# Edge counts summed on GpSimd from finished sections, with contiguous pair one-hots and narrower sections

## What was changed

The plane of edge counts goes, with its one-hots and matmuls. GpSimd instead adds up the 25 tiles of each finished section, and what it leaves is a count for each source partition; the hidden layer sums it over the partitions with a matmul of ones. One-hots of pairs whose window is 12 or more columns are made by four tensor_scalars, one for each chunk, contiguous in the column, instead of one tensor_tensor with the chunks interleaved. The sections are 204 to 270 columns wide, 3193 in all, instead of 13 times 272 (3536). The gathered groups of the first round come behind the first section instead of behind the last. The core of the diff:

```diff
-SEC_COLS = 272
+SEC_COLS = (268, 252, 270, 247, 238, 267, 240, 261, 221, 230, 243, 252, 204)
+MOST_COLS = max(SEC_COLS)
...
-PLANES = N_TILES + 1
+TALL_WIN = 12
+FIRST_BUILT = 1
...
-        adj_mem = sb("adj_mem", [P, 2 * PLANES * SEC_COLS])
-        adj = [adj_mem[:, b * PLANES * SEC_COLS:(b + 1) * PLANES * SEC_COLS].rearrange("p (t d) -> p t d", d=SEC_COLS) for b in range(2)]
+        adj_mem = sb("adj_mem", [P, 2, N_TILES * MOST_COLS])
+        adj = [adj_mem[:, k % 2, 0:N_TILES * cols].rearrange("p (t d) -> p t d", d=cols) for k, cols in enumerate(SEC_COLS)]
...
-        iota_wide = h_cols[:, 1, 1200:1200 + 2 * N_TILES * A_WIN].bitcast(fp16).rearrange("p (c j) -> p c j", j=GROUP)
+        tile_sum = h_cols[:, 1, 800:800 + 6 * MOST_COLS]
+        iota_wide = h_cols[:, 1, 2500:2500 + 2 * N_TILES * TALL_WIN].bitcast(fp16).rearrange("p (c j) -> p c j", j=GROUP)
...
-                    def inverses(q):
+                    def totals(q):
                         t, n = QUADS[q]
-                        pe.wait_ge(capped_z.sem, capped_z.at(q + 1))
                         if q >= 2:
-                            pe.wait_ge(m_ready.sem, m_ready.at(q - 1))
-                        nc.tensor.matmul(ps[6 + q % 2][:, 0:n * P], ones[:, :], h_cols[:, 1, t * P:(t + n) * P], start=True, stop=True
+                            pe.wait_ge(capped_z.sem, capped_z.at(q - 1))
+                        nc.tensor.matmul(ps[6 + q % 2][:, 0:n * P], ones[:, :], agg[:, 1, t * P:(t + n) * P], start=True, stop=True
...
+                        cols = slice(t * P, (t + n) * P)
+                        dve.wait_ge(z_made.sem, z_made.at(q + 1))
+                        nc.vector.tensor_scalar(agg[:, 1, cols], ps[6 + q % 2][:, 0:n * P], 1.0, None, ALU.max).then_inc(capped_z.sem, 1)
+                        dve.wait_ge(capped_z.sem, capped_z.at(q + 1))
+                        link(nc.vector.reciprocal(agg[:, 1, cols], agg[:, 1, cols]), chain_v, dve)
+                        nc.vector.tensor_tensor(m_cols[:, cols], agg[:, 0, cols], agg[:, 1, cols], ALU.mult).then_inc(m_ready.sem, 1)
...
+        def own_inverses(dve):
+
+            for q, (t, n) in enumerate(QUADS):
+                eye = ident[:, :].rearrange("p (o c) -> p o c", o=1).broadcast_to([P, n, P])
+                own = h_cols[:, 1, 0:n * P].rearrange("p (t c) -> p t c", c=P)
+                link(nc.vector.tensor_tensor(own, agg[:, 1, t * P:(t + n) * P].rearrange("p (t c) -> p t c", c=P), eye, ALU.mult), chain_v, dve)
+                link(nc.vector.tensor_reduce(inv_count[:, t:t + n], own, AX.X, ALU.add), chain_v, dve)
...
         part_wide = [m_cols[:, 2 * pair_size + b * GROUP * D // 2:2 * pair_size + (b + 1) * GROUP * D // 2].bitcast(bf16)
                      .rearrange("p (q j) -> p q j", j=GROUP) for b in range(2)]
 
+        def load_pieces(pos):
+
+            at = SPLIT * SEC_COLS[ORDER[pos - 2]] // SEC_COLS[ORDER[pos]]
+            return (0, at), (at, N_TILES)
...
                     for u in range(UNITS):
                         unit = g * UNITS + u
-                        bank = ADJ[unit % 4]
                         if unit >= 4:
                             pe.wait_ge(adj_added.sem, unit - 3)
                         for j in range(u * UNIT_CHUNKS, (u + 1) * UNIT_CHUNKS):
-                            nc.tensor.matmul(bank[:, 0:N_TILES * w], part_wide[g % 2][:, :, j], pair_wide[g % 2][:, 0:N_TILES * w, j],
-                                             start=(j % UNIT_CHUNKS == 0), stop=(j % UNIT_CHUNKS == UNIT_CHUNKS - 1))
-                        for j in range(u * UNIT_CHUNKS, (u + 1) * UNIT_CHUNKS):
-                            last = nc.tensor.matmul(bank[:, N_TILES * w:PLANES * w], ones_b[:, :], dst_hot[:, g % 2, 0:w, j],
+                            pairs = pair_hot[g % 2][:, j, 0:N_TILES * w] if w >= TALL_WIN else pair_wide[g % 2][:, 0:N_TILES * w, j]
+                            last = nc.tensor.matmul(ADJ[unit % 4][:, 0:N_TILES * w], part_wide[g % 2][:, :, j], pairs,
                                                     start=(j % UNIT_CHUNKS == 0), stop=(j % UNIT_CHUNKS == UNIT_CHUNKS - 1))
                         last.then_inc(adj_made.sem, 1)
...
-                hot(dst_hot[:, b, 0:w, :], dst_16, w)
                 hot(part_wide[b], part_16, P)
-                hot(pair_wide[b][:, 0:N_TILES * w, :], pair_16, N_TILES * w).then_inc(pairs_ready.sem, 1)
+                if w >= TALL_WIN:
+                    for j in range(GROUP):
+                        last = nc.vector.tensor_scalar(pair_hot[b][:, j, 0:N_TILES * w], iota_pair[:, 0:N_TILES * w],
+                                                       a_pair[:, g * GROUP + j:g * GROUP + j + 1], None, ALU.is_equal)
+                else:
+                    last = hot(pair_wide[b][:, 0:N_TILES * w, :], pair_16, N_TILES * w)
+                last.then_inc(pairs_ready.sem, 1)
...
-                    into = adj[section % 2][:, :, bass.ds(column, w)]
-                    nc.vector.tensor_tensor(into, into, ADJ[unit % 4][:, 0:PLANES * w].rearrange("p (t w) -> p t w", w=w), ALU.add
+                    into = adj[section][:, :, bass.ds(column, w)]
+                    nc.vector.tensor_tensor(into, into, ADJ[unit % 4][:, 0:N_TILES * w].rearrange("p (t w) -> p t w", w=w), ALU.add
                                             ).then_inc(adj_added.sem, 1)
...
-                dve.load([sec_columns[k % 2]], sec_col_i[0:1, g0 * UNITS:g0 * UNITS + 1])
-                column = dve.snap(sec_columns[k % 2], min_val=0, max_val=AGG - SEC_COLS)
-                dve.wait_ge(adj_added.sem, (g0 + n) * UNITS)
-                if k:
-                    dve.wait_ge(counts_added.sem, k)
-                into = agg[:, 1, bass.ds(column, SEC_COLS)]
-                nc.vector.tensor_tensor(into, into, adj[k % 2][:, N_TILES, :], ALU.add).then_inc(counts_added.sem, 1)
                 if k:
                     add_product(dve, 0, k - 1, k - 1)
-            add_product(dve, 0, SECTIONS - 1, SECTIONS - 1)
-            dve.wait_ge(counts_added.sem, SECTIONS)
-            dve.wait_ge(product_added.sem, SECTIONS)
+            if k == SECTIONS - 1:
+                add_product(dve, 0, SECTIONS - 1, SECTIONS - 1)
+                dve.wait_ge(product_added.sem, SECTIONS)
+
+        def build_counts(pool):
+
+            total = [0]
+
+            def then(ins):
+                total[0] += 1
+                ins.then_inc(chain_g.sem, 1)
+                pool.wait_ge(chain_g.sem, chain_g.at(total[0]))
+
+            for k, cols in enumerate(SEC_COLS):
+                pool.wait_ge(adj_added.sem, section_end(k) * UNITS)
+                flat, part = adj_mem[:, k % 2, 0:N_TILES * cols], tile_sum[:, 0:6 * cols]
+                then(nc.gpsimd.tensor_tensor(part, flat[:, 0:6 * cols], flat[:, 6 * cols:12 * cols], ALU.add))
+                then(nc.gpsimd.tensor_tensor(part, part, flat[:, 12 * cols:18 * cols], ALU.add))
+                then(nc.gpsimd.tensor_tensor(part, part, flat[:, 18 * cols:24 * cols], ALU.add))
+                then(nc.gpsimd.tensor_tensor(part[:, 0:cols], part[:, 0:cols], flat[:, 24 * cols:25 * cols], ALU.add))
+                pool.sem_inc(tiles_read.sem, 1)
+                then(nc.gpsimd.tensor_tensor(part[:, 0:3 * cols], part[:, 0:3 * cols], part[:, 3 * cols:6 * cols], ALU.add))
+                then(nc.gpsimd.tensor_tensor(part[:, 0:cols], part[:, 0:cols], part[:, cols:2 * cols], ALU.add))
+                then(nc.gpsimd.tensor_tensor(part[:, 0:cols], part[:, 0:cols], part[:, 2 * cols:3 * cols], ALU.add))
+                pool.load([count_column], sec_col_i[0:1, k:k + 1])
+                column = pool.snap(count_column, min_val=0, max_val=AGG - MOST_COLS)
+                into = agg[:, 1, bass.ds(column, cols)]
+                then(nc.gpsimd.tensor_tensor(into, into, part[:, 0:cols], ALU.add))
...
+                act.wait_ge(tiles_read.sem, k + 1)
                 act.wait_ge(product_made.sem, 2 * k + 1)
-                zero(act, k % 2, 0, SPLIT)
+                zero(act, k % 2, 0, SPLIT * SEC_COLS[k])
                 act.wait_ge(product_made.sem, 2 * k + 2)
-                act.wait_ge(counts_added.sem, k + 1)
-                zero(act, k % 2, SPLIT, PLANES).then_inc(adj_cleared.sem, 1)
+                zero(act, k % 2, SPLIT * SEC_COLS[k], N_TILES * SEC_COLS[k]).then_inc(adj_cleared.sem, 1)
...
+                    if counts:
+                        pool.wait_ge(gathers_summed.sem, 1)
+                        build_counts(pool)
...
-                        sums(s, onehot[:, s % 2, :, :], (ones_b, onehot_b[:, s % 2, :, :]), SUMS[s % 2], scattered)
+                        sums(s, onehot[:, s % 2, :, :], (ident_b, onehot_b[:, s % 2, :, :]), SUMS[s % 2], scattered)
...
-                        build_tensor(pe)
+                        build_tensor(pe, range(FIRST_BUILT))
...
+                    if counts:
+                        build_tensor(pe, range(FIRST_BUILT, SECTIONS))
...
-                        build_scalar(act)
```

(115 more changed lines are left out.)

9 lines of the change are left out of this document (5 added, 4 removed).

## The computation

```python
def _sage_conv(x, edge_index, Wl, bl, Wr):
    src, dst = (edge_index[0], edge_index[1])
    n = x.shape[0]
    agg = jax.ops.segment_sum(x[src], dst, num_segments=n)
    cnt = jax.ops.segment_sum(jnp.ones((src.shape[0],), x.dtype), dst, num_segments=n)
    mean = agg / jnp.maximum(cnt, 1.0)[:, None]
    return mean @ Wl + bl + x @ Wr
...
h = jnp.maximum(_layernorm(x, axis=-1), 0.0)
x = x + _L0_gnn_ref(h, edge_index, ...)   # two _sage_conv, batch norm and relu between
h = jnp.maximum(_layernorm(x, axis=-1), 0.0)
x = x + _L1_gnn_ref(h, edge_index, edge_weight, edge_attr_50, ...)
h = jnp.maximum(_layernorm(x, axis=-1), 0.0)
x = x + _L2_gnn_ref(h, ..., edge_index, edge_type_8)
h = jnp.maximum(_layernorm(x, axis=-1), 0.0)
x = x + _L3_gnn_ref(h, ..., edge_weight, src, dst)
```

## The kernel as it stood

| what | value |
|---|---|
| median of three runs | 4149.33 us |
| the profiled execution, its span | 4151.72 us, 4150.0 us |
| TensorE matmul busy | 2924.0 us (70%) |
| VectorE busy | 2029.3 us (49%) |
| ScalarE busy | 1239.1 us (30%) |
| GpSimd busy | 2332.8 us (56%) |
| DMA moved | 373.59 MB, mean 90 GB/s |

### Its profile

One profiled execution on the slowest core, in us unless ns is written; L12 is line 12 of the kernel. 1 busy time (PEld: TensorE's weight loads), 2 busy tenths in 40 slices (PEclk: granted clock), 3 DMA queues, 4 the chain that ended last, 5 costly groups with the idle time before them and its releaser, 6 DMA issues. The chain is left out here.

```text
span 4150.0 us, 59303 instructions
## 1 busy us (share of the span) xinstructions
PE 2924.0 (70%) x14241; PEld 2181.4 (53%) x14241; DVE 2029.3 (49%) x6532; ACT 1239.1 (30%) x3060; POOL 2332.8 (56%) x2448
## 2 busy tenths in 40 slices
PE   2799989888888888876555556556655655555598
PEld 1455558666666666654444555444443434333376
DVE  7888742366666666663333333343343444444412
ACT  1012220222222222243333333433343444444310
POOL 3000000177777777735777777775577777777610
PEclk9999989878787778786555555566766666667698
DMA  3122207322222222223222222223322233322165
GB/s 84 68 102 102 101 24 276 131 74 72 74 72 72 74 72 72 74 91 102 53 52 53 52 86 52 86 52 122 113 86 85 56 93 93 100 86 85 45 225 187
DMA packets 130355, 373.59 MB, mean 90 GB/s; under 512 B 45057, under 2 KB 65384, under 8 KB 121794
## 3 DMA queue, kind: packets, MB, share of 16 engines
q0 software_dynamic: 76800, 157.44, 14.8%
q1 hardware_dynamic: 53442, 214.80, 14.1%
HBM read 261.10 MB, written 110.97 MB: 90 GB/s over the span
## 5 line engine op out<-in xcount | busy, mean ns | idle before, releaser
L1134 POOL DMA_INDIRECT rows<-rel_table,cur_idx x1568 | 1499.9, 957 | 604.0 <-issue 455.9
L1190 PE MATMUL ps<-onehot,rows 128*128 128x64 f32 x4800 | 927.4, 359 | 893.2 <-DMA rows<-rel_table,cur_idx 741.8
L1190 PEld LDWEIGHTS ps<-onehot,rows 128*128 128x128 f32 x4800 | 853.0, 267 | 1062.6 <-issue 769.4
L1296 ACT ACTIVATE h_cols<-m_cols,agg 128x128 bf16<-128x128 bf16 x2304 | 691.6, 387 | 1166.3 <-DVE m_cols L1411 1166.3
L1134 POOL DMA_INDIRECT rows<-table,cur_idx x832 | 793.7, 954 | 344.3 <-issue 235.3
L1379 DVE TENSOR_TENSOR agg<-agg,ps 128x64 f32 (+1 forms) x600 | 133.7, 223 | 920.7 <-PE ps L1190 905.1
L1222 PE MATMUL ps<-m_cols,h_cols 128*128 128x100 bf16 (+10 forms) x2304 | 473.6, 382 | 117.9 <-ACT h_cols L1296 117.8
L954 PE MATMUL ps<-adj_mem,h_rows 128*128 128x272 f32 x1950 | 492.1, 407 | 0.9 <-DVE adj_mem L1024 0.9
L1222 PEld LDWEIGHTS ps<-m_cols,h_cols 128*128 128x128 bf16 x2304 | 263.1, 130 | 281.2 <-issue 160.8
L954 PEld LDWEIGHTS ps<-adj_mem,h_rows 128*128 128x128 f32 x1950 | 371.5, 195 | 72.5 <-DVE adj_mem L1024 1.0
L1184 PE MATMUL ps<-sq_w,adj_mem 128*128 128x128 f32 x1584 | 407.0, 396 | 0.0
(11 more groups left out here) (197 smaller groups left out, 2536.3 us busy)
## 6 DMA issues: line engine op xcount, KB each, us to landing
sec_dram<-adj_mem SPq DMA_DIRECT2D x22, 3400.0 KB, 11.0
adj_mem<-sec_dram SPq DMA_DIRECT2D x22, 1768.0 KB, 6.9
adj_mem<-sec_dram SPq DMA_DIRECT2D x22, 1632.0 KB, 6.9
rows<-rel_table,cur_idx POOLq DMA_INDIRECT x1568
adj_mem<-in_attr_cols SPq DMA_DIRECT2D x204, 100.0 KB
rows<-table,cur_idx POOLq DMA_INDIRECT x832
rel_table<-h_cols SPq DMA_DIRECT2D x25, 512.0 KB, 2.6
rel_table<-m_cols SPq DMA_DIRECT2D x25, 512.0 KB, 2.6
```

The costliest lines, as they stand in the source:

```text
L1134: nc.gpsimd.indirect_dma_start(rows[:, s, j, :], None, source, bass.IndirectOffsetOnAxis(ap=cur_idx[:, s, j:j + 1], axis=0)).then_inc(gath ...
L1190: last = nc.tensor.matmul(into[:, 0:WIN], rows[:, s, j, :], hot[:, j, :], start=(j == 0), stop=(j == GROUP - 1))
L1296: last = nc.scalar.activation(weight_hot[m][:, p, j, :], part_hot[m][:, j, :], ACT.Copy, scale=a_weight[:, p, edge])
```

## Timing with the edit

The kernel now needs 0.9% more time.

The changed kernel took 4186.9 us (median of four runs, 4183.25 to 4190.58) against 4150.16 us of the kernel before: a ratio of 1.009, with a 95% interval of 1.0072 to 1.0107, so 0.9% slower. The profiled execution has a span of 4185.7 us. The forecast was 4110 us, 39 us faster than the kernel before; it came out 37 us slower.

The account below looks back on a forecast made before the run. Broad groups of the first edge round were to become bound by VectorE, which already paced narrow ones. From 4150.16 us, 85 us of savings against a 45 us GpSimd charge gave 4110 us, between 4055 and 4200.

Parts of the forecast that it names:

- the charge for GpSimd: GpSimd's additions, 25 terms for each of 3193 columns, hold up VectorE's one-hots: 45 us charged against the savings.
- The price per element: GpSimd's 80,000 elements at the memset's price of 11.9 us for 14144: 67 us, with two inputs surely more.
- The rival that the prediction named: Each long GpSimd add stops VectorE throughout: some 130 us in the bound stage, about 4195 us; slower had 0.43.
- The savings: Gains from groups, section ends, narrower sections and the hidden layer's start, before the GpSimd charge: 85 us in sum.
- The narrower sections: Section products: 3193 columns instead of 3536, two thirds in rounds that wait for them alone; about 30 us saved.
- Broad groups and section ends: First edge round: 96 broad groups, VectorE-bound at 3.0 to 3.1 us, save about 30 us; section ends 6 us.
- Narrow groups: First edge round: VectorE sets the pace for narrow windows; the narrow 96 groups save about 16 us.
- The hidden layer: The start of the hidden layer, after the first edge round, may save 3 us.

## Afterwards

### Why the prediction was wrong

**The main cause.** The edge counts went from TensorE and VectorE to GpSimd, whose additions read SBUF. While one of them runs, VectorE's one-hot comparisons (they make the matrices that TensorE multiplies) stand still, and VectorE sets the pace of the first edge round, where TensorE waited 217 us for them. With the additions left out and all else of the change kept, the kernel took 4063.6 us instead of 4186.9 us: they cost 123 us (119 us if each is set against the kernel before that was timed with it), 117 us of it in the first round. There the one-hots were busy 176.0 + 165.5 us with the additions and 122.9 + 97.9 us without, 120.7 us more for the same instructions.

**The step that failed: the charge for GpSimd.** The prediction set 85 us of savings against 45 us for "this work will hold up VectorE's one-hots". The mechanism was seen, from one gather on GpSimd that a VectorE addition had held up; its size was not: 120 us, not 45. With this term the forecast of a kernel 40 us faster became one 37 us slower. Two things made it small. The price per element was bounded from below by a memset, 0.84 ns, which gave 67 us; an addition with two SBUF inputs took 3.57 us for 1608 columns, 2.2 ns, and all of them 182 us. (The Trainium skill, "GPSIMD Engine Reference", § 3.1 Elementwise — side-by-side cycle accounting, has 4497 ns for an addition of 2048 columns, which is 2.2 ns too; the trace agrees.) And the prediction assumed that VectorE loses a part of GpSimd's time, where it loses most of it, 120.7 of 182 us: an addition holds off the comparison beside it for its whole length, one comparison gets through behind each addition, and only the sums out of PSUM, 1.3 us for a group of 19 columns, go on beside them. The rival that the prediction named, about 130 us in this stage for additions that stop VectorE for their whole length, was the mechanism, and its 4195 us lies 8 us above the time.

**The savings.** Their sum held, in part by luck: without the additions the kernel is 83 us faster than the kernel before on the same chip, where 85 us were forecast, but the broad groups gave more than their terms, and the narrow groups and the hidden layer less. That run also has no counts of the 192 groups at all. A kernel that does the counts in a 26th plane as before and keeps the rest took 4092.1 us, 54 us under its kernel before. By terms:
- The narrower sections: 30 us forecast, 12.9 + 13.6 = 26.5 us measured in the two rounds that wait for the section products.
- Broad groups and section ends: 30 us forecast at 3.0 to 3.1 us a group, and 6 us for the ends; a group of 19 columns took 2.8 us where GpSimd is idle. Sections 3 to 12, which have all the broad groups, took 252.0 us without the additions and 301.8 us before, 50 us less; the two terms were not told apart. Contiguous one-hots are read about twice as fast: from start to start, two matmuls of 450 columns took 0.79 us before (441.64 to 442.43 us), and four took 0.76 us without the additions (401.75 to 402.51 us).
- Narrow groups: 16 us forecast. Without the additions section 0 took 82.8 instead of 87.8 us (from the round's first index copy to its last sum) and sections 1 and 2 took 76.9 instead of 81.8 us, 10 us less in all.
- The hidden layer: 3 us less forecast; it became 13.7 us longer, 70.0 instead of 56.3 us. Without GpSimd's additions it took 62.3 us, so 7.7 us are theirs: TensorE's wait for the end of the round fell from 6.4 to 1.1 us with them gone. The other 6.0 us stay, and 6.5 us with the plane (62.8 us). Their likely source stands in the trace: a reciprocal on four columns for each four tiles (0.18 us) became one on 512 columns, 3.35 us; six of those and one of 128 columns take 21.1 us. The reciprocal was not tried by itself, so this is not shown.

**What was ruled out.** That the four tensor_scalars for broad windows cost the time: they are in the 4063.6 us and the 4092.1 us kernel, both faster than the one before. That the additions delay the clearing of the buffers: VectorE has no wait for the clearing in the sections, and memsets of about the same total length on GpSimd (173.9 against 182 us), in the place of the additions, left the two sections without tensor_scalars as fast as with GpSimd idle (76.9 us for both, 96.5 us with the additions). The same memsets did hold up the tensor_scalars of the broad groups, 179.9 instead of 97.9 us, so that kernel took 4146.3 us: work on GpSimd that only writes is not free either. The new place of the gathered groups was not tried by itself; it is in all of these kernels.

### What to carry to other kernels

Work moved to GpSimd is off the path only if VectorE's instructions at the same time do not need what GpSimd holds: sort VectorE's instructions into those with two SBUF inputs, tensor_scalars from SBUF to SBUF, and those with an input from PSUM. Here additions on GpSimd held up the first two, memsets the tensor_scalars alone, and neither the third. Where VectorE sets the pace, charge it with a large part of GpSimd's time: 120.7 of 182 us for the additions, and 82 of 174 us for the memsets, some of which had no tensor_scalars beside them. Price the moved work by a row of the same operation with the same number of inputs, not by a memset. When a small operation on a few columns becomes the same operation on a whole row, price the operation again: on 512 columns VectorE's reciprocal took 3.35 us and a multiplication 0.69 us.

### What the runs showed of the hardware that was not expected

- Memsets on GpSimd, 173.9 us in all, did not touch VectorE's comparisons of two SBUF inputs (122.9 us with and without them), but held up tensor_scalars from 16-bit SBUF to 16-bit SBUF (97.9 to 179.9 us).
- A reciprocal of 512 fp32 columns on VectorE took 3.35 us, and one of 128 columns 0.95 us: 6.3 ns for each further column, where a tensor_scalar of 512 columns from PSUM took 0.69 us.
- TensorE's granted clock was lower where it waited more for VectorE: 0.78 to 0.79 as a mean over sections 3 to 12 after the change, between the two levels of 1.2 and 2.4 GHz, with TensorE busy 240 of 395 us, against 0.90 in the same sections without the additions, with TensorE busy 235 of 294 us.
